# The down product as seven block products for each token tile pair, with the sums kept on chip

### What is the reference?

```python
x = layernorm(x + attention(x))                 # x: 2048 tokens x 1024, fp32; one head of 256
Wg, Wu, Wd = dequant4(gate), dequant4(up), dequant4(down)    # 1024x2752, 1024x2752, 2752x1024
h = silu(x @ Wg) * (x @ Wu)                     # 2048 x 2752
out = layernorm(x + h @ Wd)                     # 2048 x 1024
# dequant4: (4-bit weight - (4-bit zero + 1)) * scale, zero and scale by the row's group index
```

### Which lines change?

The down product is made of seven products of blocks too. Token tiles go in pairs (2 x 128), inner tiles in pairs, and the output in two halves of 512. The inner pairs come in sets of 2, 3, 3 and 3; for each set the seven weight blocks of it (three plain from `wd`, four combined ones from the new tensor `wt`) are on chip, and the eight token pairs are gone through, so that there are 4 x 8 = 32 cycles of seven products, each with 2 or 3 inner tiles and 3 passes. GpSimd makes the combined weights (`combine`) during the second half of the gate and up product, after the plain tiles are stored, and they are stored as well. The corners are added into 16 whole rows tiles of fp32 on chip (`y`), which start with the residual; the seven-product loop of gate and up is carried on over the down product (`product(n)` up to `ALL`), so that its blocks of h are summed by GpSimd and split three products ahead. The high halves of the weight blocks are made by ScalarE, the low halves by VectorE, those of B11, T1 and T4 by GpSimd. The rest tile of h is now stored with 128 rows, the upper 64 zero. The class `Down` is gone.

```diff
+SETS = (2, 3, 3, 3)
+MOST = max(SETS)
+TOKEN_PAIRS = NKEY // 2
+FIRST_PAIR = HALVES * SLOTS
+PAIRS = len(SETS) * TOKEN_PAIRS
+ALL = PRODUCTS + 7 * PAIRS
+CYCLE, LAST_CYCLE = ("P5", "P2", "P7", "P1", "P6", "P4", "P3"), ("P5", "P7", "P2", "P4", "P3")
+USED_BY = {"B11": "P1", "B21": "P2", "B22": "P3", "T4": "P4", "T1": "P5", "T2": "P6", "T3": "P7"}
+ON_POOL = ("B11", "T1", "T4")
...
 class Dequant:
+    def combine(self, pool, u):
+        a, b = self.val[(u - 1) % 3], self.val[u % 3]
+        b11, b12, b21, b22 = a[:, 0:BANK], a[:, BANK:HID], b[:, 0:BANK], b[:, BANK:HID]
+        for v in (u - 1, u):
+            pool.wait_ge(self.stored[v % 3], self.store_count(v) - 16)
+        pool.tensor_tensor(out=b11, in0=b12, in1=b11, op=ALU.subtract).then_inc(self.combined, 1)
...
+        pool.tensor_tensor(out=b12, in0=b22, in1=b12, op=ALU.subtract).then_inc(self.combined, 1)
...
+        pool.tensor_tensor(out=b22, in0=b22, in1=b11, op=ALU.subtract).then_inc(self.combined, 1)
...
+        pool.tensor_tensor(out=b21, in0=b21, in1=b22, op=ALU.subtract).then_inc(self.sums_made, 1)
...
+        for v in (u - 1, u):
+            pool.dma_start(self.d["wt"][v - UNITS_IN], self.val[v % 3][:, :]).then_inc(self.stored[v % 3], 16)
...
+def splits_at(n):
+    if n < PRODUCTS + 4 or n - 4 >= ALL:
+        return None
+    name, h, jj = product(n - 4)
+    g, tp, _ = of_pair(jj) if h == HALVES else (0, 0, 0)
+    if h < HALVES or tp < TOKEN_PAIRS - 1 or g == len(SETS) - 1:
+        return None
+    return g + 1, TAKES[name]
...
+    def load_third(self, sp, g, name):
+        if g:
+            sp.wait_ge(self.ready, position(USED_BY[name], HALVES, g * TOKEN_PAIRS - 1) + 1)
...
+        first, pairs = sum(SETS[:g]), SETS[g]
+        tiles = self.d[src].rearrange("(i h) p c -> h p i c", h=2)[half][:, first:first + pairs, bass.ts(col, BANK)]
+        sp.dma_start(self.td[name].bitcast(F32)[:, 1, 0:pairs, :], tiles).then_inc(self.td_in[name], 16)
...
+    def gpsimd_third(self, pool):
...
+        for j in range(PAIRS):
...
+            if j + 1 < PAIRS:
+                self.sums_first(pool, jj + 1)
+            if j:
+                add(jj - 1, "21")
+                add(jj - 1, "12")
+            if last:
+                self.third_lo(pool, g + 1, "B11")
+            if after:
+                self.third_lo(pool, g, "T4")
+            add(jj, "22")
+            if j + 1 < PAIRS:
+                self.sums_last(pool, jj + 1)
+            if last:
+                self.third_lo(pool, g + 1, "T1")
+            if g == len(SETS) - 1 and tp:
+                rstd(2 * tp - 2)
+                rstd(2 * tp - 1)
+        add(FIRST_PAIR + PAIRS - 1, "21")
+        add(FIRST_PAIR + PAIRS - 1, "12")
...
     def vector(self, dve):
...
+            elif third and name == "P2":
...
+                y = self.y[2 * tp][:, 0:BANK]
+                dve.tensor_tensor(y, a, y, ALU.add).then_inc(self.y11_done, 1)
+            elif third and name == "P4":
+                dve.tensor_tensor(self.p1s[s][:, :], self.p1s[s][:, :], b, ALU.add).then_inc(self.c21_done, 1)
+            elif third and name == "P3":
+                dve.wait_ge(self.u2_done, full(jj))
+                dve.tensor_tensor(self.u2[s][:, :], self.u2[s][:, :], c, ALU.add).then_inc(self.c12_done, 1)
...
     def tensor(self, pe):
-        for n in range(PRODUCTS):
+        for n in range(ALL):
...
-            for i in range(QUAD):
+            for i in range(depth(jj)):
                 mm = three_pass(pe, ps[:, bank, :], (hl[:, 0, i, :], hl[:, 1, i, :]), (tok[:, 0, i, :], tok[:, 1, i, :]),
-                                opens and i == 0, i == QUAD - 1, chained=True)
+                                opens and i == 0, i == depth(jj) - 1, chained=True)
...
-class Down:
...
```

More of the change, by code:

```diff
@@ L922, in makes_block @@
 def makes_block(n):
-    return n < PRODUCTS and n % IN_HALF not in (REST_SUM, REST_FOURTH)
+    return n < ALL and (n >= PRODUCTS or n % IN_HALF not in (REST_SUM, REST_FOURTH))
 def last_product(b):
-    return max(n for n in range(b, min(b + 8, PRODUCTS)) if block_of(n) == b)
+    return max(n for n in range(b, min(b + 8, ALL)) if block_of(n) == b)
 def full(jj):
@@ L955, in turns_at @@
 def turns_at(n):
+    if n > PRODUCTS:
+        return range(0)
     h, i = n // IN_HALF, n % IN_HALF
@@ L980, in __init__ @@
         assert m.at <= keep["v_at"]
+        self.hf = [Map(nc, keep["k_at"] + 16384 + 8192 * s).put(f"c_hf{s}", [P, 2 * MOST, 2 * P], F32) for s in range(2)]
         m = Map(nc, keep["v_at"])
@@ L1011, in load_weights @@
         if jj >= 2:
-            name, last = ("R2", TILES) if is_rest(jj - 2) else ("P4", (jj - 2) % SLOTS)
-            sp.wait_ge(self.slo_done, block_of(position(name, (jj - 2) // SLOTS, last)) + 1)
-            sp.wait_ge(self.s_step, 4 * full(jj - 2))
-        if is_rest(jj):
+            if is_rest(jj - 2):
+                at = position("R2", (jj - 2) // SLOTS, TILES)
+            elif jj - 2 >= FIRST_PAIR:
+                at = position("P4", HALVES, jj - 2 - FIRST_PAIR)
+            else:
+                at = position("P4", (jj - 2) // SLOTS, (jj - 2) % SLOTS)
+            sp.wait_ge(self.slo_done, block_of(at) + 1)
+            sp.wait_ge(self.s_step, 4 * full(jj - 2))
+        if jj >= FIRST_PAIR:
+            g, tp, pairs = of_pair(jj)
+            if g == 0 and tp % 2 == 0:
+                for p in range(2):
+                    sp.wait_ge(self.h_out[tp // 2 % 2][p], 16 * SLOTS // 2 * (tp // 4 + 1))
+            first = 2 * sum(SETS[:g])
+            src = self.d["hs"][first:first + 2 * pairs].rearrange("n p t -> p n t")[:, :, 2 * P * tp:2 * P * (tp + 1)]
+            sp.dma_start(self.hf[s][:, 0:2 * pairs, :], src).then_inc(self.wf_in[s], 16)
+        elif is_rest(jj):
             sp.dma_start(self.wf[s][:, 0, :, :], self.d["w_rest"]).then_inc(self.wf_in[s], 16)
@@ new lines, in load_sums @@
+    def load_sums(self, sp, tp):
+        after = ("P6", "P7", "R3", "P4", "R2", "R2", "R2", "R2", "R4", "R4", "R4", "R4")
+        for t in (2 * tp, 2 * tp + 1):
+            if t < len(after):
+                at = position(after[t], HALVES - 1, TILES if after[t][0] == "R" else TILES - 1)
+                sp.wait_ge(self.ready, at + 1)
+            elif t == len(after):
+                for p in range(2):
+                    sp.wait_ge(self.h_out[0][p], 16 * SLOTS)
+                    sp.wait_ge(self.h_out[1][p], 16 * SLOTS)
+            sp.dma_start(self.y[t][:, :], self.d["x1_scratch"][t * P:(t + 1) * P, :]).then_inc(self.y_in[tp % 4], 16)
@@ new lines, in y_loaded, with third_hi, third_lo @@
+    def y_loaded(self, eng, tp):
+        eng.wait_ge(self.y_in[tp % 4], 32 * (tp // 4 + 1))
+    def third_hi(self, act, g, name):
+        pairs = SETS[g]
+        act.wait_ge(self.td_in[name], 16 * (g + 1))
+        t = self.td[name]
+        act.activation(t[:, 0, 0:pairs, :], t.bitcast(F32)[:, 1, 0:pairs, :], ACT.Copy).then_inc(self.td_hi_done, 1)
+    def third_lo(self, eng, g, name):
+        pairs, t = SETS[g], self.td[name]
+        order = list(FIRST_SPLIT)
+        done = self.td_lo_pool if name in ON_POOL else self.td_lo_done
+        eng.wait_ge(self.td_hi_done, 7 * g + order.index(name) + 1)
+        eng.tensor_tensor(out=t[:, 1, 0:pairs, :], in0=t.bitcast(F32)[:, 1, 0:pairs, :],
+                          in1=t.bitcast(F32)[:, 0, 0:pairs, :], op=ALU.subtract).then_inc(done, 1)
@@ new lines, in third_split, with blocks @@
+    def third_split(self, pe, g, name):
+        if name in ON_POOL:
+            pe.wait_ge(self.td_lo_pool, len(ON_POOL) * g + ON_POOL.index(name) + 1)
+        else:
+            order = [b for b in FIRST_SPLIT if b not in ON_POOL]
+            pe.wait_ge(self.td_lo_done, len(order) * g + order.index(name) + 1)
+    def blocks(self, jj):
+        if jj < FIRST_PAIR:
+            w = self.wf[jj % 2]
+            return w[:, 0, 0:QUAD, :], w[:, 0, QUAD:KT, :], w[:, 1, 0:QUAD, :], w[:, 1, QUAD:KT, :]
+        hf = self.hf[jj % 2].rearrange("p (i h) t -> p h i t", h=2)
+        return [hf[:, half, 0:depth(jj), bass.ts(t, P)] for t in range(2) for half in range(2)]
@@ L1061, in block_lo @@
                           ).then_inc(self.slo_done, 1)
     def sums_first(self, pool, jj):
[L1065 to L1069, removed]
+        base, k = 4 * (full(jj) - 1), depth(jj)
+        a11, _, a21, a22 = self.blocks(jj)
+        s1, s2, s3 = (self.sf[i][:, 0:k, :] for i in range(3))
@@ L1185, in sync @@
                 self.dq.all_stored(sp, UNITS)
-                down.load_ahead(sp)
+                self.load_third(sp, 0, "B11")
+                self.load_third(sp, 0, "T2")
             if last and j == TILES - 1:
[L1188 to L1191, removed]
+                self.load_third(sp, 0, "T1")
+            self.load_weights(sp, jj + 2)
+            if last and j == TILES - 1:
+                self.load_third(sp, 0, "B21")
+                self.load_sums(sp, 0)
+                continue
             if h == 0 and j == TILES - 1:
```

(138 more changed lines are left out.)

380 lines of the change are left out of this document (125 added, 255 removed).

### Where does the old version spend its time?

The page is one execution under the profiler, slowest core; times in us unless marked ns, Lnnn a source line. Parts: engine busy times, 40 slices in busy tenths (PEclk is TensorE's granted clock), DMA queues, the critical chain, the costliest instruction groups (busy, mean ns, idle before and its releaser), DMA issues.

```text
span 1788.6 us, 21336 instructions
## 1 busy us (share of the span) xinstructions
PE 1731.2 (97%) x7944; PEld 1428.2 (80%) x7944; DVE 1094.1 (61%) x1480; ACT 578.8 (32%) x942; POOL 586.0 (33%) x597
## 2 busy tenths in 40 slices
PE   8999899978999999999999999999999999999997
PEld 7888677756888888878888888888888888888885
DVE  7566777844877886645677777687553325432332
ACT  4223233322523323323433333333342223323332
POOL 4232534752456563552244435444000000000111
PEclk9999999998999999999999999999999999999999
DMA  6666464674535654444444555554643336435344
GB/s 216 222 205 225 152 224 130 247 273 146 178 128 179 206 170 139 153 178 146 165 159 133 172 178 161 162 189 131 205 149 100 113 117 202 144 111 156 121 149 154
DMA packets 108550, 298.94 MB, mean 167 GB/s; under 512 B 13237, under 2 KB 14481, under 8 KB 102048
## 3 DMA queue, kind: packets, MB, share of 16 engines
q1 hardware_dynamic: 84096, 207.52, 34.3%
q0 software_dynamic: 23920, 86.91, 15.2%
q10 hardware_dynamic: 432, 3.15, 0.5%
HBM read 211.48 MB, written 86.32 MB: 166 GB/s over the span
## 4 chain that ended last, share of the span: by engine, by line
PE 80%; DMA 7%; DVE 5%; POOL 4%; issue 2%; ACT 1%; SPq 0%; ACTq 0%; POOLq 0%; DVEq 0%
PE ps L90 27%; PE ps L91 26%; PE ps L92 26%; DMA d_sz<-table_up,idx_in 1%; PE ps L1104 1%; DMA c_xe<-x_scratch 1%; POOL b_x L648 1%; DVE b_stats L509 1%; DMA d_sz<-table_gate,idx_in 1%; DMA xe_scratch<-b_xe 1%; DMA xe_scratch<-c_xe 1%; DMA b_x<-x 1%; DVE b_neg_max L753 1%; DVE d_val L153 1%; DVE b_pt_lo L734 1%
## 5 line engine op out<-in xcount | busy, mean ns | idle before, releaser
L1465 DVE TENSOR_TENSOR e_h<-e_h 128x512 fp32r<-128x512 f32 (+1 forms) x176 | 121.7, 691 | 274.9 <-ACT e_h L1460 274.9
L90 PE MATMUL ps<-e_w,e_h 128*128 128x512 f32 (+1 forms) x704 | 276.2, 392 | 0.0
L91 PE MATMUL ps<-e_w,e_h 128*128 128x512 f32 (+1 forms) x704 | 273.9, 389 | 0.0
L92 PE MATMUL ps<-e_w,e_h 128*128 128x512 f32 (+1 forms) x704 | 273.9, 389 | 0.0
L90 PE MATMUL ps<-c_T,c_s 128*128 128x512 f32 x680 | 266.0, 391 | 3.7 <-DVE c_s L1060 3.7
L91 PE MATMUL ps<-c_T,c_s 128*128 128x512 f32 x680 | 265.1, 390 | 0.0
L92 PE MATMUL ps<-c_T,c_s 128*128 128x512 f32 x680 | 264.6, 389 | 0.0
L1460 ACT ACTIVATE e_h<-e_h 128x512 fp32r<-128x512 f32 (+1 forms) x176 | 111.1, 631 | 313.3 <-DMA e_h<-hs 307.4
L90 PE MATMUL ps<-c_B,c_s 128*128 128x512 f32 x528 | 207.2, 392 | 0.0
L92 PE MATMUL ps<-c_B,c_s 128*128 128x512 f32 x528 | 206.4, 391 | 0.0
L91 PE MATMUL ps<-c_B,c_s 128*128 128x512 f32 x528 | 206.3, 391 | 0.0
(11 more groups left out here) (159 smaller groups left out, 3085.3 us busy)
## 6 DMA issues: line engine op xcount, KB each, us to landing
c_wf<-w_in SPq DMA_DIRECT2D x42, 1024.0 KB, 6.9
e_h<-hs SPq DMA_DIRECT2D x168, 256.0 KB, 3.2
w_in<-d_val POOLq DMA_DIRECT2D x48, 448.0 KB, 6.5
hs<-c_h SPq DMA_DIRECT2D x84, 256.0 KB, 2.7
wd<-d_val POOLq DMA_DIRECT2D x22, 512.0 KB, 6.4
e_w<-wd SPq DMA_DIRECT2D x42, 256.0 KB, 4.3
a_x_f<-xT SPq DMA_DIRECT2D x32, 256.0 KB, 6.8
b_x<-x SPq DMA_DIRECT2D x16, 512.0 KB, 7.5
```

The source lines that it names most:

```text
L90: pe.matmul(out, lhs[0], rhs[0], start=first, stop=False, skip_group_check=chained)
L91: pe.matmul(out, lhs[0], rhs[1], start=False, stop=False, skip_group_check=chained)
L92: return pe.matmul(out, lhs[1], rhs[0], start=False, stop=last, skip_group_check=chained)
L1465: dve.tensor_tensor(self.h[s][0:rows, 1, :], self.h[s].bitcast(F32)[0:rows, 1, :], self.h[s].bitcast(F32)[0:rows, 0, :], ALU.subtract).the ...
```

### How long did it take before?

| | before |
|---|---|
| time, median of 3 runs | 1794.57 us (1790.74 to 1796.8) |
| profiled execution: its time, its span | 1790.45 us, 1788.6 us |
| PE busy | 1731.2 us (97%), 7944 matmuls |
| DVE, ACT, POOL busy | 1094.1, 578.8, 586.0 us |
| mean DMA rate | 167 GB/s |
| chain that ended last | PE 80%, DMA 7%, DVE 5%, POOL 4% |
| last matmul begins, last instruction ends | 1778.07, 1788.6 us |

### Faster or slower?

Run time went up by 1.3%.

| | before | after |
|---|---|---|
| time, median | 1793.41 us (4 runs) | 1816.58 us (1813.04 to 1819.64, 4 runs) |
| profiled span | 1788.6 us | 1812.1 us |
| first matmul of the down product | 1294.6 us | 1332.2 us |
| its last matmul | 1777.9 us | 1792.9 us |
| from there to the end | 10.7 us | 19.2 us |

The kernel became slower: the ratio is 1.0131 with a 95% interval of 1.0104 to 1.0158. The table splits the 23.5 us between the two spans. The down product itself is 22.6 us shorter (460.7 against 483.3 us). The stage ahead of it, the second half of the gate and up product, whose matmuls are the same as before, ends 37.6 us later, and the end is 8.5 us longer.

What follows compares the result with a forecast made beforehand. The prediction took TensorE's matmul count to bound the kernel where the change acts. Its terms, -60 + 6 + 5 + 3 + 3 = -43 us, gave 1752 us, with a range of 1734 to 1776 us.

Steps and rivals of the forecast that it cites:

- 264 matmuls: Down product: seven products per token pair make 1848 matmuls instead of 2112, 264 fewer at 0.227 us each, 60 us off.
- the changes of set: Down product, where weight blocks are replaced: 6 us added at the first change, 2 to 3 us at each other.
- the end: After the down product: one more addition on GpSimd and whole rows to store add 3 us.
- the combined weights: Second half of the gate and up product: making the combined weights there adds 3 us.
- its room in the down product: GpSimd, idle in most of this stage before, needs about 7 of 9.5 us a cycle in the first set, 9 of 14.3 later.
- The chain of one block: Set change: block freed by its last product, needed six products later; load, ScalarE's half and GpSimd's half take about 12 us.
- An ordinary cycle: Down product cycles: GpSimd's sums and additions hold; VectorE's six additions and seven small subtractions take about 7 us.
- the rival named in the prediction: Down product: GpSimd's in-order queue loses 2 us in each of 32 cycles; with set changes 1816 us; chance of slower 0.03.

### Why was the prediction wrong?

The prediction was 1752 us (1734 to 1776), 43 us faster; the kernel took 1816.58 us and is 1.3% slower. Its sum was: 60 us off for 264 matmuls, 11 us back for the changes of set, 3 for the end, 3 for the combined weights made during the second half of the gate and up product.

**The main cause: the combined weights, forecast at 3 us, cost 38 us.** This is the step that failed. Eleven times in that half GpSimd, whose instructions run in order, now waits for two plain weight tiles to land in device memory (6.6 us in the mean) and then makes four differences (1.4 to 1.5 us each in the mean) before it goes on to the weight sums that the running gate and up product needs, and before it issues the stores that VectorE's next dequantized tile and, at the end, the down product's first load wait for. TensorE stood still 28.7 us in six waits and ran at the 1.2 GHz level after the longer ones, so that the down product began at 1332.2 us instead of 1294.6. With the wait and the differences left out and all stores kept, it began at 1294.4 us and the kernel took 1774.24 us. With the wait alone kept it took 1779.63 us, with the differences alone 1783.65 us: at the start of the down product they cost 3.4 and 6.6 us when alone, 37.8 us together (2.4, 8.0 and 39.9 us counted from the same matmul at about 940 us). The prediction judged GpSimd by its room in the down product, and charged the stage ahead of it a round number, 3 us, without following GpSimd's queue there.

**The matmuls were right.** 1848 instead of 2112 ran, 0.227 us each while nothing was waited for; this is worth the 60 us.

**The changes of set were too small in the sum: 11 us forecast, 31 us measured.** With the weight blocks loaded once and used for all four sets, the down product took 429.4 instead of 460.7 us. The chain of one block was seen rightly (it is free only after its last product; load, ScalarE's half and the other half on GpSimd follow), but two things that it does to the rest were left out. One is that GpSimd's halves of 1536 columns (3.4 to 4.9 us) and VectorE's operations hold each other up: with all low halves on VectorE the kernel took 12.6 us less, 1803.96 us. The other is what stands behind a block in the queues of ScalarE and VectorE, as at the first change:

```profile
1410.10 1.48 ACT L1190 ACTIVATE e_B<-e_B 128x1536 fp32r<-128x1536 f32 x1 [6.25 <-DMA e_B<-wd]
1411.66 3.43 POOL L1197 TENSOR_TENSOR e_B<-e_B 128x1536 fp32r<-128x1536 f32 x1 [1.42 <-ACT e_B L1190]
1412.03 3.48 DVE L1241 TENSOR_TENSOR c_s<-c_hf,c_s 128x384 fp32r<-128x384 f32 x1 [6.63 <-ACT c_s L1235]
1415.56 0.80 PE L90 MATMUL ps<-e_B,c_s 128*128 128x512 f32 x1 [6.76 <-DVE c_s L1241]
```

ScalarE stood 6.25 us until the block had landed, with the split of the next block of h behind it in its order; VectorE's part of that split, 0.55 us in quiet places, then took 3.48 us beside GpSimd's half, and TensorE waited 6.8 us for it. With all low halves on VectorE the same wait was still 5.2 us. How the rest of the 31 us divides is not taken apart.

**An ordinary cycle was right.** GpSimd and VectorE keep up, as forecast: with the blocks loaded once, 440 matmuls ran in 100 us. So the rival named in the prediction, GpSimd behind in all 32 cycles with 1816 us, has the measured time by luck and the wrong mechanism: the time went while the gate and up product still ran, and at the changes of set. Only in the last set, with the layer norm among the adds, were cycles longer, four of them 15.5 instead of 14.4 us from first matmul to first matmul, some 5 us in all; no run isolates this.

**The end was forecast at 3 us and is 8.5 us longer.** The timeline of the kernel after the change shows GpSimd's order there:

```profile
1795.59 0.23 POOL L550 TENSOR_SCALAR e_var_eps<-e_mv 128x1 f32<-128x1 f32 x1 [2.63 <-DVE e_mv L545]
...
1796.98 1.27 POOL L1456 TENSOR_TENSOR e_y<-e_y,c_p1s 128x512 f32<-128x512 f32 x1
1798.40 1.26 POOL L1456 TENSOR_TENSOR e_y<-e_y,c_u 128x512 f32<-128x512 f32 x1
...
1801.31 0.23 POOL L550 TENSOR_SCALAR e_var_eps<-e_mv 128x1 f32<-128x1 f32 x1 [1.65 <-DVE e_mv L545]
```

The last two additions stand behind the norm of an earlier tile, which waits for VectorE's statistics, though TensorE was done at 1793. This is read from the trace and was not tried.

Against the forecast that is 35 us more for the combined weights, 20 for the changes of set, 5 for the last set and 5 for the end, 65 us in all, and 65 us lie between the forecast and the measured time. With the two large causes left out together, the wait and the differences on the one hand and the reloading of the weight blocks on the other, the kernel took 1754.35 us, 62.2 us less. That this is near the forecast of 1752 us does not bear it out: that kernel leaves out work for which the forecast had charged 14 us.

### What carries over to other kernels?

Work that is moved onto an engine "with room" has to be placed in that engine's order of instructions: what counts is how long it holds up what stands behind it, a wait for a store's landing included, against the slack of that work, and not the engine's busy share. Two holds that nearly fit into the slack one by one (3.4 and 6.6 us lost here) can cost several times their sum in a row (37.8 us here). Where a resident block is replaced, count from its last use to its next the whole chain of load and preparation, and ask which two engines collide in it and what stands behind it in each engine's order.

### What did the runs show of the hardware?

VectorE slows down beside GpSimd in a way that depends on its operands. By form, 1400 to 1700 us of the kernel after the change:

```profile
L1241 DVE TENSOR_TENSOR c_s<-c_hf,c_s 128x384 fp32r<-128x384 f32 x55 | 65.9, 1198 | 10.2 <-ACT c_s L1235 10.1
...
L1600 DVE TENSOR_TENSOR c_p1s<-c_p1s,ps 128x512 f32<-128x512 f32 x19 | 13.0, 683 | 0.3
```

The subtraction with both inputs in SBUF took 1.2 us in the mean for 384 columns (0.55 us in quiet places, up to 3.8), while the addition of 512 columns with one input in PSUM kept its 0.68 us. The Trainium skill, page "SBUF — State Buffer", section "Who interferes with whom", states the same of VectorE instructions with at most one SBUF input, outside the two-port modes: they do not contend with GpSimd.

TensorE's granted clock fell to 0.50, its 1.2 GHz level, after waits of 1.96, 4.8, 4.9, 7.7 and 8.9 us in the middle of a full stage: matmul starts were 0.43 us apart after them. A wait of much the same length did not always do this: after one of 2.85 us (matmuls again from 795.8 us) the clock stayed at 1.00, and after the same one, 2.90 us long, in the kernel with the wait alone kept it fell. Behind the wait of 8.9 us came seven distances of 0.40 to 0.60 us, 1.5 us more than at the full clock.
